# Cross attention of a decoder layer: second pair's projection a batch ahead, last pair's transposes behind the next first projection, outputs by halves

**Trace summary.** How to read it: one execution, slowest core, us unless ns; L and a number is a source line. 1 busy time by engine, 2 the same in 40 slices (tenths; PEclk the granted TensorE clock), 3 DMA queues, 4 the chain that set the end, 5 groups by cost and what they waited for, 6 DMA issues and landing times. The chain is left out here.

```text
span 3556.3 us, 71258 instructions
## 1 busy us (share of the span) xinstructions
PE 3401.6 (96%) x23735; PEld 3012.0 (85%) x23735; DVE 1824.4 (51%) x4570; ACT 1601.9 (45%) x3722; POOL 1239.1 (35%) x1743
## 2 busy tenths in 40 slices
PE   6999999998999999999999969999999999999997
PEld 5888888886888888888888759899998988988987
DVE  5777777775766566666666532422224343334331
ACT  2444444444666556665666532322224343334331
POOL 3555555552444444444444401121112122122111
PEclk8999999997999999999999979999999999999999
DMA  2000010003110100110001031411114431313321
GB/s 85 25 35 29 24 35 35 35 30 136 37 42 29 41 31 34 41 41 29 35 35 36 19 138 53 147 53 53 49 51 147 147 140 60 127 71 142 106 90 43
DMA packets 97810, 225.86 MB, mean 64 GB/s; under 512 B 7776, under 2 KB 8032, under 8 KB 97760
## 3 DMA queue, kind: packets, MB, share of 16 engines
q1 hardware_dynamic: 83936, 174.89, 13.8%
q0 software_dynamic: 13824, 50.34, 3.9%
HBM read 165.40 MB, written 59.80 MB: 63 GB/s over the span
## 5 line engine op out<-in xcount | busy, mean ns | idle before, releaser
L1567 ACT ACTIVATE e_hf<-e_H,e_b1cur 128x256 f32<-128x256 f32 x512 | 215.4, 473 | 901.4 <-PE e_H L50 900.9
L48 PE MATMUL e_H<-e_xh,e_w1h 128*128 128x256 f32 x2048 | 581.0, 284 | 26.1 <-DVE e_w1l L1624 13.1
L1630 DVE TENSOR_TENSOR e_hl<-e_hf,e_hh 128x512 fp32r<-128x512 f32 x256 | 165.6, 689 | 833.5 <-ACT e_hh L1573 833.5
L49 PE MATMUL e_H<-e_xl,e_w1h 128*128 128x256 f32 x2048 | 580.8, 284 | 0.0
L50 PE MATMUL e_H<-e_xh,e_w1l 128*128 128x256 f32 x2048 | 580.8, 284 | 0.0
L48 PEld LDWEIGHTS e_H<-e_xh,e_w1h 128*128 128x128 f32 x2048 | 394.0, 192 | 34.0 <-issue 16.0
L48 PE MATMUL e_Y<-e_w2h,e_hh 128*128 128x512 f32 x1024 | 400.2, 391 | 4.0 <-DVE e_hl L1630 3.5
L49 PE MATMUL e_Y<-e_w2l,e_hh 128*128 128x512 f32 x1024 | 399.9, 391 | 0.0
L50 PE MATMUL e_Y<-e_w2h,e_hl 128*128 128x512 f32 x1024 | 398.3, 389 | 0.0
L49 PEld LDWEIGHTS e_H<-e_xl,e_w1h 128*128 128x128 f32 x2048 | 394.0, 192 | 4.6
L50 PEld LDWEIGHTS e_H<-e_xh,e_w1l 128*128 128x128 f32 x2048 | 394.0, 192 | 0.0
(11 more groups left out here) (208 smaller groups left out, 8558.1 us busy)
## 6 DMA issues: line engine op xcount, KB each, us to landing
e_raw<-in_L_ffn_W_dram SPq DMA_DIRECT2D x64, 1024.0 KB, 7.3
e_xraw<-x2T SPq DMA_DIRECT2D x32, 512.0 KB, 3.2
e_acc<-x POOLq DMA_DIRECT2D x32, 512.0 KB, 4.2
x<-e_acc POOLq DMA_DIRECT2D x32, 512.0 KB, 3.1
out_dram<-e_res POOLq DMA_DIRECT2D x32, 512.0 KB, 3.2
a_xs<-in_x_dram SPq DMA_DIRECT2D x17, 512.0 KB, 3.2
x<-c_acc SPq DMA_DIRECT2D x17, 512.0 KB, 2.8
x2T<-c_outT SPq DMA_DIRECT2D x17, 512.0 KB, 2.9
```

The costliest lines, as they stand in the source:

```text
L48: pe.matmul(out, sh, mh, start=first, stop=False)
L49: pe.matmul(out, sh, ml, start=False, stop=False)
L1567: last = act.activation(hf[j][:, a, :], H_ps[2 * (c % 2) + j][:, a * L:(a + 1) * L], ACT.Gelu, bias=b1cur[:, FT * c + 2 * j + a:FT * c + 2 ...
L1630: dve.tensor_tensor(hl[c % 2][:, 2 * j:2 * j + 2, :], hf[j][:, :, :], fp(hh[c % 2][:, 2 * j:2 * j + 2, :]), ALU.subtract).then_inc(s["h_lo ...
```

**Starting point.**

| | before |
|---|---|
| median of 3 runs | 3559.29 us (3558.94 to 3559.98) |
| profiled execution, its own time | 3558.03 us |
| span of the profiled execution | 3556.3 us |
| PE busy, whole span | 3401.6 us (96%) |
| PE / DVE / ACT / POOL busy in 1100 to 1200 us (cross attention) | 98.47 / 61.80 / 60.20 / 45.20 us |
| granted TensorE clock in that stretch | 1.00 |

**Reference program.**

```python
def _L0_xattn_ref(query, key, value, Wq, Wk, Wv, Wo):      # query = x, key = value = ctx_1024
    q, k, v = heads(query @ Wq), heads(key @ Wk), heads(value @ Wv)   # 16 heads of 64
    scores = q @ k.T / sqrt(64)
    scores = where(abs(i - j) > 128, -inf, scores)
    out = softmax(scores) @ v
    return out @ Wo
x = _layernorm(x + _L0_xattn_ref(x, ctx_1024, ctx_1024, ...))
```

**Patch.** The lists of steps are put in another order; the work is the same. `prj` of pair 1 goes to the tail of the batch before as `nprj 1`, between `nv 2` and `y 7`. `T` of pair 7 goes from before `nprj 0` to behind it, and `V 7` behind `nv 0`. In the last pair the order is now `nx 1`, `y 4`, `nx 2`, `V 6`, `nx 3`, `y 5`. The output step `y` is cut into two row tiles: the second tile of `y 1` goes from pair 4 to pair 5. `end` becomes `pend`, run on VectorE in pair 1 of the next batch; `norm` goes from pair 1 to pair 2, and GpSimd's `deviation` from pair 0 to pair 1.

```diff
+def ys(i):
+    return [("y", i, t) for t in range(T)]
+FILL2 = {1: [("v", 1)], 2: [("v", 3)], 3: [("xt", 0)] + ys(0), 4: [("xt", 1), ("y", 1, 0)], 5: [("y", 1, 1)] + ys(2), 6: ys(3) + [("nx", 0)]}
 def pair_pe(m):
     steps = [("S", m)] if m else []
     if m == PAIRS - 1:
-        return steps + [("y", m - 3), ("nx", 1), ("V", m - 1), ("nx", 2), ("y", m - 2), ("nx", 3), ("T", m, 0), ("T", m, 1)]
-    steps += [("prj", m + 1)]
-    steps += [("V", m - 1)] if m else []
-    steps += {1: [("v", 1)], 2: [("v", 3)], 3: [("xt", 0)], 4: [("xt", 1)]}.get(m, [])
-    steps += [("y", m - 3)] if m >= 3 else []
-    steps += [("nx", 0)] if m == PAIRS - 2 else []
+        return steps + [("nx", 1)] + ys(4) + [("nx", 2), ("V", m - 1), ("nx", 3)] + ys(5)
+    steps += [("prj", m + 1)] if m else []
+    steps += ([("y", 1, 1), ("V", m - 1)] + ys(2) if m == 5 else [("V", m - 1)] + FILL2[m]) if m else []
     return steps + [("T", m, 0), ("T", m, 1)]
-PE2 += [("nprj", 0), ("V", 7), ("nv", 0), ("y", 6), ("nS", 0), ("nv", 2), ("y", 7)]
+PE2 += [("nprj", 0), ("T", 7, 0), ("T", 7, 1), ("nv", 0), ("V", 7)] + ys(6) + [("nS", 0), ("nv", 2), ("nprj", 1)] + ys(7)
...
 def pair_act(m):
-    steps = [("S", m)] if m else []
-    steps += [("prj", m + 1)] if m + 1 < PAIRS else [("nx", 1)]
-    steps += [("V", m - 1)] if m else []
...
+    if m == PAIRS - 1:
+        return [("nx", 1), ("S", m), ("nx", 2), ("V", m - 1), ("nx", 3), ("outhi", m - 1)]
+    steps = [("S", m), ("prj", m + 1), ("V", m - 1)]
...
 def pair_dve(m):
-    steps = [("S", m), ("T", m - 1, 1)] if m else []
-    steps += [("prj", m + 1)] if m + 1 < PAIRS else [("nx", 1)]
...
+    if m == PAIRS - 1:
+        return [("S", m), ("T", m - 1, 1), ("nx", 1), ("nx", 2), ("V", m - 1), ("nx", 3)]
+    steps = [("S", m), ("T", m - 1, 1)] + ([("pend", 0)] if m == 1 else []) + [("prj", m + 1), ("V", m - 1)]
...
-DVE2 += [("T", 7, 1), ("nprj", 0), ("V", 7), ("nv", 0), ("nS", 0), ("nv", 2), ("end", 0)]
+DVE2 += [("nprj", 0), ("T", 7, 0), ("T", 7, 1), ("nv", 0), ("V", 7), ("nS", 0), ("nv", 2), ("nprj", 1)]
```

More of the change, by code:

```diff
@@ L728, in pair_pe @@
+    steps += [("prj", m + 1)] if m else []
+    steps += ([("y", 1, 1), ("V", m - 1)] + ys(2) if m == 5 else [("V", m - 1)] + FILL2[m]) if m else []
     return steps + [("T", m, 0), ("T", m, 1)]
 PE2 = [st for m in range(PAIRS) for st in pair_pe(m)]
-PE2 += [("nprj", 0), ("V", 7), ("nv", 0), ("y", 6), ("nS", 0), ("nv", 2), ("y", 7)]
-FIRST_PE2 = [("nx", j) for j in range(4)] + [("nprj", 0), ("nv", 0), ("nS", 0), ("nv", 2)]
+PE2 += [("nprj", 0), ("T", 7, 0), ("T", 7, 1), ("nv", 0), ("V", 7)] + ys(6) + [("nS", 0), ("nv", 2), ("nprj", 1)] + ys(7)
@@ L736, in pair_act @@
+FIRST_PE2 = [("nx", j) for j in range(4)] + [("nprj", 0), ("nv", 0), ("nS", 0), ("nv", 2), ("nprj", 1)]
 def pair_act(m):
-    steps = [("S", m)] if m else []
-    steps += [("prj", m + 1)] if m + 1 < PAIRS else [("nx", 1)]
-    steps += [("V", m - 1)] if m else []
-    steps += {1: [("v", 1)], 2: [("v", 3)], 3: [("xt", 0)], 4: [("xt", 1)], PAIRS - 2: [("nx", 0)], PAIRS - 1: [("nx", 2), ("nx", 3)]}.get(m, [])
-    return steps + [("T", m, 0), ("T", m, 1)] + ([("outhi", m - 1)] if m else [])
+    if m == 0:
+        return [("T", 0, 0), ("T", 0, 1)]
+    if m == PAIRS - 1:
+        return [("nx", 1), ("S", m), ("nx", 2), ("V", m - 1), ("nx", 3), ("outhi", m - 1)]
+    steps = [("S", m), ("prj", m + 1), ("V", m - 1)]
+    steps += {1: [("v", 1)], 2: [("v", 3)], 3: [("xt", 0)], 4: [("xt", 1)], PAIRS - 2: [("nx", 0)]}.get(m, [])
+    return steps + [("T", m, 0), ("T", m, 1), ("outhi", m - 1)]
@@ L745 @@
 ACT2 = [st for m in range(PAIRS) for st in pair_act(m)]
-ACT2 += [("nprj", 0), ("V", 7), ("nv", 0), ("outhi", 7), ("nS", 0), ("nv", 2)]
+ACT2 += [("nprj", 0), ("T", 7, 0), ("T", 7, 1), ("nv", 0), ("V", 7), ("outhi", 7), ("nS", 0), ("nv", 2), ("nprj", 1)]
 FIRST_ACT2 = FIRST_PE2
 def pair_dve(m):
-    steps = [("S", m), ("T", m - 1, 1)] if m else []
-    steps += [("prj", m + 1)] if m + 1 < PAIRS else [("nx", 1)]
-    steps += [("V", m - 1)] if m else []
-    steps += {1: [("v", 1), ("norm", 0)], 2: [("v", 3)], 3: [("xt", 0)], 4: [("xt", 1)], PAIRS - 2: [("nx", 0)],
-              PAIRS - 1: [("nx", 2), ("nx", 3)]}.get(m, [])
+    if m == 0:
+        return [("T", 0, 0)]
+    if m == PAIRS - 1:
+        return [("S", m), ("T", m - 1, 1), ("nx", 1), ("nx", 2), ("V", m - 1), ("nx", 3)]
+    steps = [("S", m), ("T", m - 1, 1)] + ([("pend", 0)] if m == 1 else []) + [("prj", m + 1), ("V", m - 1)]
+    steps += {1: [("v", 1)], 2: [("v", 3), ("norm", 0)], 3: [("xt", 0)], 4: [("xt", 1)], PAIRS - 2: [("nx", 0)]}.get(m, [])
@@ L771 @@
 LAST_ACT2 = last_of(ACT2, ("lxt", 0), ("lxt", 1))
-LAST_DVE2 = last_of(DVE2, ("lnorm", 0), ("lxt", 0), ("lxt", 1))
+LAST_DVE2 = last_of(DVE2, ("end", 0), ("lnorm", 0), ("lxt", 0), ("lxt", 1))
 RBANKS2 = 4
@@ L796 @@
 V_PIECES = [[piece(2, c, k) for k in range(KT)] for c in range(2)]
-FIRST_PIECES = {("nx", 3): V_PIECES[0], ("nprj", 0): [piece(0, 1), piece(1, 1)]}
-BODY_PIECES = {("prj", m): [piece(0, m + 1), piece(1, m + 1)] for m in range(1, PAIRS - 1)}
+FIRST_PIECES = {("nx", 3): V_PIECES[0], ("nprj", 0): [piece(0, 1), piece(1, 1)], ("nprj", 1): [piece(0, 2), piece(1, 2)]}
+BODY_PIECES = {("prj", m): [piece(0, m + 1), piece(1, m + 1)] for m in range(2, PAIRS - 1)}
 BODY_PIECES |= {("T", m, 0): [piece(3, m - 1)] if m else V_PIECES[1] for m in range(PAIRS)}
@@ L801 @@
 FIRST_ACT2, FIRST_DVE2 = [[piece(0, 0), piece(1, 0)] + with_pieces(st, FIRST_PIECES) for st in (FIRST_ACT2, FIRST_DVE2)]
-ACT2_0, DVE2_0 = [with_pieces(st, BODY_PIECES) for st in (ACT2, DVE2)]
+ACT2_0, DVE2_0 = [with_pieces([st for st in order if st[0] != "pend"], BODY_PIECES) for order in (ACT2, DVE2)]
 SPLITS = [st for st in FIRST_ACT2 + ACT2_0 if st[0] == "w"]
@@ L1000, in batch @@
                         output_low(b, m - 1)
-                    elif follows:
+                    if m == 1 and follows:
                         deviation(b - 1, own)
@@ L1122, in body @@
                         last.then_inc(s["out_ready"], 1)
-                    elif kind == "end":
-                        dve.wait_ge(s["acc_in"], 16 * (b + 1))
-                        dve.wait_ge(s["y_ready"], b + 1)
+                    elif kind in ("end", "pend"):
+                        done = b + (kind == "end")
+                        dve.wait_ge(s["acc_in"], 16 * done)
+                        dve.wait_ge(s["y_ready"], done)
                         for t in range(T):
@@ L1128, in body @@
                         last.then_inc(s["y_dve"], 1)
-                        dve.wait_ge(s["y_dve"], b + 2)
+                        dve.wait_ge(s["y_dve"], done + 1)
                         for t in range(T):
@@ L1140, in _ @@
             with dve.Fori(1, B - 1) as b:
-                body(b, DVE2, OwnSteps(b))
-            body(B - 1, LAST_DVE2, OwnSteps(B - 1))
+                body(b, DVE2, OwnSteps(b - 1))
+            body(B - 1, LAST_DVE2, OwnSteps(B - 2))
         @block.tensor
@@ L1147, in body @@
                 ring = Ring2(b)
-                split = {("nprj", 0): piece(1, 0), ("nv", 0): V_PIECES[0][-1]} if first else {}
+                split = {("nprj", m): piece(1, m) for m in range(2)} | {("nv", 0): V_PIECES[0][-1]} if first else {}
                 if isinstance(b, int) and b == 0:
-                    split = {("prj", m): piece(1, m) for m in range(1, PAIRS)} | {("y", m): piece(3, m) for m in range(PAIRS)}
+                    split = {("prj", m): piece(1, m) for m in range(2, PAIRS)} | {("y", m, 0): piece(3, m) for m in range(PAIRS)}
                     split |= {("v", 1): V_PIECES[1][-1]}
@@ L1198, in body @@
                     elif kind == "y":
+                        t = step[2]
                         pe.wait_ge(s["o_lo"], PAIRS * b + i + 3)
@@ L1201, in body @@
                             pe.wait_ge(s["y_dve"], b + 1)
[L1202 to L1206, removed]
+                        q = slice(t * P, (t + 1) * P)
+                        last = product3(pe, Y_ps[t][:, :], (oTh[i % 3][:, q], oTl[i % 3][:, q]), (wh[3][:, i, :], wl[3][:, i, :]),
+                                        i == 0, i == PAIRS - 1)
+                        if step == ("y", PAIRS - 1, T - 1):
                             last.then_inc(s["y_ready"], 1)
```

**Forecast.** Cross attention was taken as bound by TensorE (busy 98.47 us in 1100 to 1200 us); changed waits summed to about zero per batch, -8 to +5 us over 15 batches, giving 3557 us, 8 times in 10 between 3545 and 3566.

**Effect.** About level: a run takes 0.24% more time than it did.

The changed kernel takes 3568.93 us (median of 12 runs, 3567.36 to 3572.67); the kernel before, timed beside it, takes 3560.92 us (median of 12). The ratio is 1.0024, 95% interval 1.0017 to 1.0031: slower, by 8.0 us.

The account below looks back on a forecast made before the run.

Parts of the forecast that it names:

- the sum per batch itself: TensorE's waits removed and added in one cross attention batch: -0.54 - 0.35 + 0.6 + 0.3 us, about zero.
- the four terms: Per batch: pair 1's scores -0.54 us, pair 5's transposes -0.35, pair 4's transposes +0.6, pair 7's projection +0.3.
- The scores of pair 1 no longer wait: Pair 1: the 0.54 us wait per batch for the low half of the projection ends with that projection placed earlier.
- a new wait of 0.6 us in pair 4: Pair 4: transposes begin 5.98 us after the scores; second head's, 0.5 us later, wait for probabilities ready at 7.07 us.
- a hidden one of 0.35 us: Pair 5: transposes take 1.39 us where others take 1.04; half of `y 1` fills the difference.
- that projection waits 1.0 us for the last input transposes: Pair 7: `nx 3` is ready after 7.1 us, TensorE there after 6.1; against 0.7 us of earlier waits, plus 0.3.
- the waits that pair 7 had before: Pair 7: 0.7 us of waits in the kernel before, set against the new 1.0 us cost.
- The way to the slower side: Pair 1: VectorE's `pend`, 3 us, delays bank returns; with the waits added in pairs 4 and 7, 3568 us.
- both new waits falling away: Pairs 4 and 7: if neither added wait appears, some -1.3 us a batch, 3540 us.
- The lean to a small gain: Over 15 batches between -8 and +5 us, leaning to a small gain, as GpSimd may be earlier than placed.

**Why the prediction was wrong.**

The forecast was 3557 us, within 0.2% likeliest, and the change is slower by 8.0 us (3568.93 us, ratio 1.0024, interval 1.0017 to 1.0031).

- **The main cause: the layer norm's last step on VectorE, moved from pair 1 to pair 2.** It takes 0.9 us and now stands ahead of the maxima of pair 3. Those start 1.98 us after the scores instead of 1.17, GpSimd's division ends as much later, and TensorE waits with the transposes of pair 3's second head: pair 3 takes 8.35 us instead of 7.63, in every batch. At its old place the step stood just as far ahead of the maxima of pair 2 and cost nothing, because there the value projection keeps TensorE busy until 7.59 us after the scores; in pair 3 the transposes are due at 6.66 us, and the chain had some 0.2 us to spare. With this step alone moved into a gap of VectorE, behind the subtraction for pair 1's second head, the changed kernel took 3559.69 us (0.9995 of the kernel before, 0.9985 to 1.0005). With this step alone moved as the change moves it, the old kernel took 3574.16 us (1.0038, 1.0024 to 1.0052).
- **The step that failed is the sum per batch itself**, "-0.54 - 0.35 + 0.6 + 0.3, about zero": it held TensorE's moved steps alone and had no term for the norm, though the change moves it. With the norm out of the way the changed batch takes 72.96 us against 73.11 before, so the four terms together are worth about -0.15 us, near the zero that was forecast; the missing term is plus 0.73.
- **The scores of pair 1 no longer wait** for their projection. Forecast -0.54 us a batch; the stretch from the scores of pair 0 to those of pair 1 went from 9.57 to 9.00 us.
- **Half an output step moved from pair 4 to pair 5.** Forecast: a new wait of 0.6 us in pair 4, a hidden one of 0.35 us gone from pair 5. With that half put back a batch took 73.48 us instead of 73.69, so +0.21 net where +0.25 was forecast.
- **Pair 7, its transposes moved behind the next batch's first projection.** Forecast: that projection waits 1.0 us for the last input transposes, net +0.3. Measured: a wait of 0.93 us; with pair 7's old order put back a batch took 73.42 us instead of 73.69, net +0.27.
- **The way to the slower side was named wrongly.** It was put at 3568 us, near the measured time by luck: the reason given was the statistics and the residual sum, 3 us of VectorE in pair 1, holding up bank returns. Pair 1 takes 8.55 us before and 8.57 after: those 3 us stand behind the maxima and hide under TensorE.
- **The time named for both new waits falling away, 3540 us, was never reached, as both came.** Its -1.3 us a batch does not follow from the forecast's own terms either: without the new waits these give -0.54 - 0.35 - 0.7 (the last for the waits that pair 7 had before), about -1.6.
- The lean to a small gain rested on GpSimd being earlier than placed. It was so by 0.1 us only: the transposes of pair 4's second head go on 6.97 us after the scores, where 7.07 was taken.

The changed kernel's trace put the wait in pair 3 down to VectorE's pooled sum, the row sums of the finished batch. In the run with the norm moved into the gap the same transposes began at about 1052.0 us, while that sum ran until 1052.27, so they do not need it; what they do need is GpSimd's division, which ended at 1054.08 us in the changed kernel, 0.05 us before they went on. The Trainium skill, "Perfetto Trace Analysis", section "Identifying Performance Opportunities", says that the same bubble repeated on the engine that should be busy can mean too few buffers in SBUF or PSUM. Here it does not: the bubble came 13 times in 13 batches, and the place of one VectorE step removed it with the four banks as they were.

**What to carry to other kernels.**

When a diff reorders the lists of several engines, go through each engine's list, not that of the bound engine alone, and ask of each moved step what stands right behind it. A short step ahead of the start of a chain through three engines (maxima, exponentials, division) delays the chain's end by nearly its own length (0.8 of 0.9 us here), and costs what exceeds the slack there: nothing in pair 2, 0.7 us in pair 3, which starts its transposes 0.9 us sooner. The same step behind the chain's start, where VectorE idled anyway, cost nothing. A wait's total is not what the kernel gains when it is removed: the wait of pair 7 was 12.1 us over 13 batches, and undoing it brought 0.27 us a batch, some 3.5 us. Compare the length of the whole period.

**What was not expected of the hardware.**

Nothing in the durations. The releaser that the profile names, which it infers, can be wrong when two engines end within a few hundredths of a microsecond: here 1054.08 (GpSimd) and 1054.11 (VectorE, the pooled sum's 1053.42 plus 0.69), for transposes that went on at 1054.13.
